# Two more attention heads turned by VectorE and moved by DMA, and a new order on every engine

## The diff under test

Ten heads instead of eight are turned by VectorE and moved; they move in two sets, heads 0 to 7 and heads 8 and 9, each with sixteen DMAs and semaphores of its own that alternate by unit. TensorE transposes two heads instead of four. The PSUM bank that held TensorE's transposed probabilities becomes a third shared bank, and projections, transposes and results take turns in the three. The test for zero rows stays on VectorE as a compare, the product with the inverse goes to GpSimd, and the DMAs that write and spread the share are sent from ScalarE's queue. Most stages with several waits now name another one first. Each engine's list has a new order. The diff, cut to its core:

```diff
-MOVED = 8
+MOVED = 10
...
+HALVES = (0,8), (8,10)
...
-MISC = {"rows": (0, 1), "qk": (0, 1, 0), "out": (1, 1), "v": (0, 1)}
+MISC = {"rows": (0, 2), "qk": (2, 0, 2), "out": (0, 1), "v": (0, 1), "turn": (2, 1)}
...
-        probT_bank = psum("probT_bank")
         values_bank = psum("values_bank")
-        misc_bank = [psum(f"misc_bank{i}") for i in range(2)]
+        misc_bank = [psum(f"misc_bank{i}") for i in range(3)]
...
+        blocks_moved = [[sem(f"blocks_moved{h}{i}") for i in range(2)] for h in range(len(HALVES))]
...
+        def wait_moved(engine, half, u):
+            engine.wait_ge(blocks_moved[half][u.k % 2], 16 * QUADS * QUADS * (u.k // 2 + 1))
...
-            def move_blocks(u, to):
-
+            def move_blocks(u, part):
+
+                half, to = part // QUADS, part % QUADS
+                a, b = HALVES[half]
+                n = TILES * TILES * HEAD
...
-                sync.wait_ge(heads_ready, u.before(1).count(PARTS, 1))
-                sync.wait_ge(blocks_done, u.count(MOVED // PAIR, MOVED // PAIR))
+                sync.wait_ge(blocks_done, u.count(MOVED // PAIR, b // PAIR))
+                sync.wait_ge(heads_ready, u.before(1).count(PARTS, 1 if b <= 2 * GROUP else PARTS))
                 for of in range(QUADS):
-                    sync.dma_start(moved[to * HEAD:(to + 1) * HEAD, of, :],
-                                   blocks[of * HEAD:(of + 1) * HEAD, to, :]).then_inc(blocks_moved[to], 16)
-
...
+                    sync.dma_start(moved[to * HEAD:(to + 1) * HEAD, of, a * n:b * n],
+                                   blocks[of * HEAD:(of + 1) * HEAD, to, a * n:b * n]
+                                   ).then_inc(blocks_moved[half][u.k % 2], 16)
...
                 for stage, role, i in (
-                    (move_blocks, attend, 2), (move_blocks, attend, 0), (move_blocks, attend, 1),
-                    (move_blocks, attend, 3), (write_share, attend, 0), (spread_share, attend, 0),
-                    (store, output, 0),
+                    (move_blocks, attend, 3), (move_blocks, attend, 1), (move_blocks, attend, 0),
+                    (move_blocks, attend, 4), (store, output, 0), (move_blocks, attend, 5), (move_blocks, attend, 7),
+                    (move_blocks, attend, 6), (move_blocks, project, 2),
...
+            def make_share(u, _):
+                pool.wait_ge(nonzero_done, u.count(1, 1))
+                pool.wait_ge(share_rows_done, u.count(1, 0))
+                nc.gpsimd.tensor_tensor(share[:, 0:TILES * HEADS], nonzero[:, :], inverse[:, :], ALU.mult
+                                        ).then_inc(share_done, 1)
...
                 for stage, role, i in (
-                    (add_half, attend, 2), (add_half, attend, 3), (add_rest, attend, 0), (add_half, attend, 4),
-                    (add_half, attend, 5), (add_half, attend, 6), (add_half, attend, 7), (add_rest, attend, 1),
-                    (heads_low, output, 0), (add_half, attend, 8), (add_half, attend, 9), (add_half, attend, 10),
-                    (add_half, attend, 11), (heads_low, output, 1), (invert_deviation, norm, 0),
-                    (add_rest, attend, 2), (add_half, project, 0), (add_half, project, 1),
-                    (add_output_bias, attend, 0),
+                    (add_half, attend, 4), (add_output_bias, attend, 0), (add_half, attend, 5),
+                    (add_half, attend, 6), (add_half, attend, 7), (add_rest, attend, 1), (add_half, attend, 8),
+                    (add_half, attend, 9), (heads_low, output, 0), (add_half, attend, 10), (add_half, attend, 11),
+                    (heads_low, output, 1), (invert_deviation, norm, 0), (add_rest, attend, 2),
+                    (add_half, project, 0), (add_half, project, 1), (add_half, project, 2), (add_half, project, 3), (make_share, attend, 0),
+                    (add_rest, project, 0),
...
+            def write_share(u, _):
+                act.wait_ge(share_rows_done, u.count(1, 1))
+                act.dma_start(share_dram[u.k, :, :, :].rearrange("c a j -> a c j"), share_rows[:, :]).then_inc(share_written, 16)
+
+            def spread_share(u, _):
+
+                act.wait_ge(share_written, u.count(16, 16))
+                act.wait_ge(heads_done, u.before(1).count(PARTS, PARTS))
+                for a in range(QUADS):
+                    row = share_dram[u.k, 0:TILES * HEADS, :, :].rearrange("(g a q) b j -> a g (q b j)", g=GROUPS, a=QUADS)
+                    act.dma_start(sharesT[a * HEAD:(a + 1) * HEAD, :, :],
+                                   row[a:a + 1, :, :].to_broadcast([HEAD, GROUPS, N])).then_inc(share_spread, 16)
...
                 for q in range(TILES):
-                    act.wait_ge(neg_done, u.count(2 * HEADS, 2 * step + q + 1))
+                    if q > 0:
+                        act.wait_ge(neg_done, u.count(2 * HEADS, 2 * step + q + 1))
...
             def copy_probT(u, step):
                 n = step - MOVED
...
+                act.wait_ge(probT_ready, u.count(TURNED, n + 1))
                 act.wait_ge(heads_ready, u.before(1).count(PARTS, PARTS))
-                act.wait_ge(probT_ready, u.count(TURNED, n + 1))
                 nc.scalar.activation(probT[:, n, :, :].rearrange("p a b -> p (a b)"),
-                                     probT_bank[:, :], ACT.Copy).then_inc(act_copy_done, 1)
+                                     misc_bank[MISC["turn"][n]][:, :], ACT.Copy).then_inc(act_copy_done, 1)
...
                 for stage, role, i in (
-                    (exps, attend, 1), (rows_high, project, 1), (exps, attend, 2), (copy_probT, output, 10),
-                    (exps, attend, 3), (exps, attend, 4), (exps, attend, 5), (copy_qk, project, 0),
-                    (load_rows, norm, 0), (exps, attend, 6), (exps, attend, 7), (copy_probT, output, 11),
-                    (copy_qk, project, 1), (heads_high, output, 0), (copy_qk, project, 2), (exps, attend, 8),
-                    (exps, attend, 9), (load_bias, project, 0), (exps, attend, 10), (heads_high, output, 1),
-                    (exps, attend, 11), (copy_probT, attend, 8), (normalise, norm, 0), (normalise, norm, 1),
-                    (copy_probT, attend, 9), (exps, project, 0), (rows_high, norm, 0),
+                    (exps, output, 11), (exps, attend, 0), (normalise, project, 0), (normalise, project, 1),
+                    (copy_probT, output, 10), (exps, attend, 1), (rows_high, project, 0), (load_bias, project, 0),
+                    (rows_high, project, 1), (exps, attend, 2), (exps, attend, 3), (exps, attend, 4),
+                    (write_share, output, 0), (load_rows, norm, 0), (exps, attend, 5), (exps, attend, 6),
+                    (exps, attend, 7), (spread_share, output, 0), (copy_probT, output, 11), (copy_qk, project, 0),
+                    (copy_qk, project, 1), (heads_high, output, 0), (exps, attend, 8), (exps, attend, 9),
+                    (exps, attend, 10), (copy_qk, project, 2), (heads_high, output, 1),
...
             def turn_blocks(u, pair):
-                if pair == 0:
-                    for moves in blocks_moved:
-                        dve.wait_ge(moves, u.before(1).count(16 * QUADS, 16 * QUADS))
+                if u.k == 0 and pair == 0:
+                    dve.wait_ge(vo_low_done, 2)
                 dve.wait_ge(exp_done, u.count(2 * HEADS, 4 * pair + 4))
+                for half, (a, b) in enumerate(HALVES):
+                    if u.k > 0 and PAIR * pair == a:
+                        wait_moved(dve, half, u.before(1))
...
             def find_share(u, _):
                 dve.wait_ge(exp_done, u.count(2 * HEADS, 2 * HEADS))
+                dve.wait_ge(share_done, u.count(1, 0))
                 nc.vector.reciprocal(inverse[:, :], sums[u.k % 2][:, :, :].rearrange("p h q -> p (h q)")).then_inc(guard_done, 1)
                 dve.wait_ge(eighth_done, u.count(GROUPS, GROUPS))
                 nc.vector.tensor_reduce(largest[:, :], guard[u.k % 2][:, :, :, :].rearrange("p h q n -> p (h q) n"), AX.X, ALU.max,
                                         apply_absolute_value=True).then_inc(guard_done, 1)
 
-            def make_share(u, _):
+            def test_guard(u, _):
                 dve.wait_ge(guard_done, u.count(2, 2))
-                nc.vector.scalar_tensor_tensor(
-                    out=share[:, 0:TILES * HEADS], in0=largest[:, :], scalar=0.0, in1=inverse[:, :],
-                    op0=ALU.not_equal, op1=ALU.mult).then_inc(share_done, 1)
+                nc.vector.tensor_scalar(nonzero[:, :], largest[:, :], 0.0, None, ALU.not_equal).then_inc(nonzero_done, 1)
...
-                    (scale_heads, late, 1), (add_value_bias, attend, 0), (add_value_bias, attend, 1),
-                    (negate_scores, attend, 0), (negate_scores, attend, 1), (negate_scores, attend, 2),
-                    (result, late, 0), (negate_scores, attend, 3), (find_share, output, 0), (make_share, output, 0),
```

(100 more changed lines are left out.)

27 lines of the change are left out of this document (8 added, 19 removed).

## The program it belongs to

```python
def attention(h, bias, Wq, Wk, Wv, bv, Wo, bo):
    q, k, v = heads(h @ Wq.T), heads(h @ Wk.T), heads(h @ Wv.T + bv)
    scores = einsum('bqhd,bkhd->bhqk', q, k) * 384 ** -0.5 + bias[:, None]
    row_nonzero = any(scores != 0, axis=-1, keepdims=True)
    p = nan_to_num(softmax(where(row_nonzero, scores, -inf)))
    return einsum('bhqk,bkhd->bqhd', p, v).reshape(b, n, 384) @ Wo.T + bo

h = maximum(layernorm(x), 0);  x = x + attention(h, adj + adj, *layer0)
h = maximum(layernorm(x), 0);  x = x + attention(h, adj, *layer1)
```

## Where the time went without the edit

| | before |
|---|---|
| time, median of three runs | 1526.56 us |
| the profiled execution's own time | 1523.32 us |
| its span in the profile | 1521.5 us |
| granted TensorE clock, mean | 0.99 |
| PE (TensorE matmul) busy | 1442.9 us, 95% |
| DVE (VectorE) busy | 1299.4 us, 85% |
| POOL (GpSimd) busy | 1283.5 us, 84% |
| ACT (ScalarE) busy | 1197.5 us, 79% |
| DMA queue of SyncE (q1), share of the 16 engines' time | 48.8% |

### Profiler output for the unedited kernel

How to read it: one execution, slowest core, us unless ns; L and a number is a source line. 1 busy time by engine, 2 the same in 40 slices (tenths; PEclk the granted TensorE clock), 3 DMA queues, 4 the chain that set the end, 5 groups by cost and what they waited for, 6 DMA issues and landing times.

```text
span 1521.5 us, 43109 instructions
## 1 busy us (share of the span) xinstructions
PE 1442.9 (95%) x13312; PEld 1199.4 (79%) x13312; DVE 1299.4 (85%) x4358; ACT 1197.5 (79%) x3913; POOL 1283.5 (84%) x1674
## 2 busy tenths in 40 slices
PE   5999999999999999999999999999999999999995
PEld 5778787887887887888888878878888878878884
DVE  5888888889888888888888888888888888888883
ACT  5887787887787877888878878877887878878883
POOL 4888888888888888888888888888888888988984
PEclk9999999999999999999999999999999999999997
DMA  5645546546545555556456455465465465564453
GB/s 180 150 98 132 136 121 143 138 119 143 141 124 142 130 129 140 128 132 147 120 141 140 120 138 142 114 145 139 118 146 137 117 141 138 129 151 120 109 134 108
DMA packets 116389, 202.34 MB, mean 133 GB/s; under 512 B 30656, under 2 KB 83392, under 8 KB 116160
## 3 DMA queue, kind: packets, MB, share of 16 engines
q1 hardware_dynamic: 99840, 179.92, 48.8%
q10 hardware_dynamic: 16320, 19.66, 4.3%
HBM read 51.64 MB, written 13.63 MB: 43 GB/s over the span
## 4 chain that ended last, share of the span: by engine, by line
PE 47%; DVE 15%; SPq 12%; issue 8%; POOL 6%; ACT 6%; DMA 5%; DVEq 0%; POOLq 0%; ACTq 0%
PE misc_bank L704 22%; SPq L231 11%; PE values_bank L663 7%; DVE neg L532 7%; PE score_bank L641 6%; PE misc_bank L735 5%; DMA moved<-blocks 4%; PE misc_bank L684 3%; PE probT_bank L653 3%; DVE stats L495 3%; ACT prob L412 2%; POOL headsT_low L334 2%; ACT normed L429 2%; POOL inv_dev L302 2%; DVE blocks L545 2%
## 5 line engine op out<-in xcount | busy, mean ns | idle before, releaser
L412 ACT ACTIVATE prob<-neg,guard 128x256 f32<-128x256 f32 x1536 | 761.0, 498 | 87.6 <-PE probT_bank L653 50.2
L532 DVE CUSTOM_DVE_ANT_0 neg<-score_bank,bias 128x256 f32<-128x256 f32 x1536 | 557.9, 416 | 46.5 <-PE score_bank L641 44.1
L317 POOL TENSOR_TENSOR half<-neg 128x256 f32<-128x256 f32 x768 | 551.4, 740 | 37.7 <-DVE guard L532 26.7
L545 DVE STREAM_TRANSPOSE blocks<-prob 128x1024 f32<-128x1024 f32 x256 | 318.4, 1244 | 80.9 <-ACT prob L412 59.9
L412 ACT ACTIVATION_READ_ACCUMULATOR prob<-neg,guard 128x1 f32 x1536 | 290.5, 189 | 0.0
L324 POOL TENSOR_TENSOR half<-half 128x512 f32<-128x512 f32 x192 | 247.7, 1290 | 18.7 <-POOL half L317 0.4
L334 POOL TENSOR_TENSOR headsT_low<-headsT,headsT_high 128x512 fp32r<-128x512 f32 (+1 forms) x128 | 129.0, 1008 | 116.6 <-ACT headsT_high L452 116.6
L641 PE MATMUL score_bank<-qk 32*128 32x256 f32 x3072 | 220.0, 400 | 5.4 <-DVE guard L532 5.4
L641 PEld LDWEIGHTS score_bank<-qk 32*128 32x128 f32 x3072 | 138.8, 184 | 45.1 <-issue 32.5
L653 PE MATMUL probT_bank<-identity,prob 128*128 128x128 f32 x1024 | 158.0, 277 | 2.1 <-ACT probT L423 1.2
L423 ACT ACTIVATE probT<-probT_bank 128x512 f32<-128x512 f32 x256 | 148.2, 579 | 11.7 <-PE probT_bank L653 11.5
(11 more groups left out here) (89 smaller groups left out, 3625.3 us busy)
## 6 DMA issues: line engine op xcount, KB each, us to landing
moved<-blocks SPq DMA_DIRECT2D x1024, 128.0 KB, 2.5
sharesT<-share_dram SPq DMA_DIRECT2D x256, 96.0 KB, 2.5
out<-rows SPq DMA_DIRECT2D x32, 384.0 KB, 3.0
rows<-x ACTq DMA_DIRECT2D x30, 384.0 KB, 3.1
bias<-adj ACTq DMA_DIRECT2D x30, 256.0 KB, 3.8
share_dram<-share_rows SPq DMA_DIRECT2D x64, 16.0 KB
rows<-x SPq DMA_DIRECT2D x2, 384.0 KB, 6.1
neg<-w0q SPq DMA_DIRECT2D x1, 576.0 KB, 5.6
```

Source lines behind the costliest of these rows:

```text
L317: nc.gpsimd.tensor_tensor(half[:, step % GROUP, :, :], n[:, :, 0:N // 2], n[:, :, N // 2:N], ALU.add).then_inc(half_done, 1)
L412: nc.scalar.activation(prob[:, (u.k * HEADS + step) % PROB, q, :], neg[:, step % NEG, q, :], ACT.Exp, scale=-1.0, bias=guard[u.k % 2][:, s ...
L532: nc.vector.tensor_tensor_reduce(out=neg[:, step % NEG, q, :], in0=score_bank[step % GROUP][:, q * N:(q + 1) * N], in1=bias[u.t % GRAPHS][ ...
L545: nc.vector.transpose(blocks[:, :, pair * n:(pair + 1) * n].rearrange("p a (b i) -> p b a i", i=HEAD), prob[:, at:at + PAIR, :, :].rearran ...
```

## A guess before measuring

The prediction took TensorE, busy for 1442.9 of 1521.5 us, to bound the kernel: 1526.6 - 79 = 1448 us, with some 20 us given back for waits, so 1468 us, range 1442 to 1515 us.

## On the chip

Change in run time: -3.0%.

The changed kernel took 1479.28 us (median of four runs, 1478.08 to 1487.65) where the kernel before took 1525.86 us: a ratio of 0.9704, 95% interval [0.9678, 0.9731], 3% faster. The forecast was 1468 us.

What follows compares the result with a forecast made beforehand.

Steps and rivals of the forecast that it cites:

- 20 of the 79 us: Given back for waits, a third of a microsecond per unit, because VectorE would hardly reach 94% busy.
- The 79 us: TensorE's transposes of probabilities, 158.0 us for four heads, are halved, so about 79 us leave the engine.
- the sum: Whole kernel: 1526.6 - 79 = 1448 us if TensorE kept its share of the span, then some 20 us given back.
- the queue that was taken to fit: SyncE's 32 moves per unit: 10.2 us for the first sixteen, 7 to 10 us for the second, within 22 us.
- The two issue times: On SyncE's queue, 0.58 us for the small write and 0.64 us for a large move, used for the second sixteen.
- a forecast of 1366 at most: VectorE's busy time, from 1299.4 us: 80 us more for a fifth transpose, less the share's 31.8, plus a compare.
- the bound of 19.1: VectorE's compare for the share should cost no more than the reciprocal of that shape, 19.1 us.

## Afterwards

### Why the time was near the forecast, and the reason was not

The forecast said: TensorE, busy for 95% of the span, sets the time; two heads fewer to transpose take about 79 us off it; VectorE and SyncE's queue have room for the work they get; 20 of the 79 us are lost to waits; so 1468 us. The kernel came to 1479.28 us. That the time is near is luck. The 79 us bought nothing that could be measured; the gain came from a shorter way round a loop over several engines, which the sum does not have: VectorE's four turns took 8.49 us from the start of the first to the end of the fourth instead of 9.62; and the queue that was taken to fit took a part of it back.

**TensorE's busy time did not set the time before.** That step failed. With the transposes and copies of heads 8 and 9 left out of the old kernel, and nothing put in their place, TensorE's busy time fell from 1442.9 to 1378.9 us and the time did not move: ratio 1.0009 [0.9993, 1.0024]. In the changed kernel, with the two remaining heads transposed twice, TensorE got 36 us of busy time back, and the ratio to the kernel before was 0.9727 [0.9702, 0.9751] against 0.9704 [0.9678, 0.9731]. So the relief of TensorE, which was the whole of the forecast gain, gave nothing that these runs can measure. (The second run puts back 36 of 64 us; four heads on TensorE in the new lists, without a new wait, were not measured.)

What held the unit before can be read from the chain of waits of the kernel before, in mid-kernel (start, duration, engine and line; one unit and the beginning of the next):

```profile
719.48 0.52 PE misc_bank L684 x3
...
721.58 0.44 PE probT_bank L653 x4
...
727.75 0.44 PE probT_bank L653 x4
728.19 4.26 PE misc_bank L704 x36
732.45 1.12 PE score_bank L641 x16
...
737.81 0.44 DVE headsT L574
...
738.33 0.43 ACT headsT_high L452
...
738.89 0.73 POOL headsT_low L334
...
740.02 0.71 POOL inv_dev L302
...
741.42 0.71 ACT normed L429
...
742.27 0.52 PE misc_bank L684 x3
```

TensorE's piece runs from the transposes of the normalised rows (L684) at 719.48 to the last scores at 733.57, 14.1 us. The other 8.7 us, to 742.27, go through VectorE's scores and scaled heads, ScalarE's copy, GpSimd's low part and deviations, and ScalarE's normalise, back to the next L684. In those 8.7 us TensorE has other work, heads 8 and 9 among it; only two of its four transposed heads (L653) stand in the chain. Take the other two out, and TensorE waits longer: with them left out, its wait for the normalised rows rose from 26.9 to 53.6 us. So a TensorE that was 95% busy was one piece of a loop, and the two heads lay outside that piece.

The Trainium skill says in "Perfetto Trace Analysis", section "Identifying the Most-Contended Engine", that the busy share of matmuls is not a good measure of how close a kernel is to the roofline, because pipelined instructions look smaller in the trace. No run here tests that. They show a second reason for care: 64 us less of busy time moved nothing, because the work stood outside the loop.

**A second loop held the unit at the same length.** The buffer of turned blocks is used anew each unit: VectorE turns eight heads, two at a time, SyncE's queue issues the moves, and the next first turn waits until they have landed. Three of VectorE's turns in the kernel before, the first and the fourth of a unit and the first of the next:

```profile
700.77 1.25 DVE L545 STREAM_TRANSPOSE blocks<-prob 128x1024 f32<-128x1024 f32 x1 [0.24 <-DMA moved<-blocks]
...
709.02 1.25 DVE L545 STREAM_TRANSPOSE blocks<-prob 128x1024 f32<-128x1024 f32 x1 [0.63 <-ACT prob L412]
...
723.53 1.25 DVE L545 STREAM_TRANSPOSE blocks<-prob 128x1024 f32<-128x1024 f32 x1 [0.17 <-DMA moved<-blocks]
```

The fourth turn ends at 710.27, the sixteen issues run to 720.52, and the next first turn starts at 723.53, 22.8 us after the one before. With eight of the sixteen moves left out, the old kernel took 1510.34 us, 1.0% less; with TensorE's two heads left out besides, 1509.08 us. So shortening the loop of moves is worth 16 us and no more while the loop over normalise stands.

**The gain came from a shorter way round these loops; that the new lists made it is shown in part.** The first loop no longer holds the unit: TensorE's part of the chain that ended last is 3%, 47% before. In the changed kernel TensorE no longer waits for normalised rows once a unit. Summed waits before the change:

```profile
PE misc_bank L684 <- ACT normed L429: 26.9, 64, 10.3
```

and after it, where the few that are left include two long ones of over 10 us:

```profile
PEld misc_bank L701 <- ACT normed L442: 14.7, 5, 10.4
...
PE misc_bank L701 <- ACT normed L442: 12.9, 2, 10.4
```

Normalise now runs at the start of ScalarE's list, and TensorE reaches it after other work. VectorE's turns stand closer together, too, and so shortened the second loop. Added up from the starts and ends of single turns and moves in the traces, as means over the same 48 units in mid-kernel (us):

| | four turns | then until the first move | moves, landing, next first turn | unit |
|---|---|---|---|---|
| kernel before | 9.62 | 0.08 | 13.33 | 23.04 |
| changed kernel | 8.49 | 0.82 | 12.92 | 22.23 |
| changed, two of VectorE's statistics between the third and the fourth turn | 9.53 | 0.22 | 12.84 | 22.60 |
| changed, twelve of the second set's sixteen moves left out | 8.46 | 0.03 | 13.01 | 21.50 |

A unit is 0.81 us shorter after the change, 52 us in 64 units at mid-kernel's pace; the measured gain is 47 us. The turns give 1.13 us of it, the moves with their landing 0.41, and 0.74 are lost because the queue starts late. That the place of the turns matters was shown by order alone: with the two statistics of 0.5 us each put between the third and the fourth turn, at the same work, the changed kernel took 1502.91 us, so 21 of its 47 us were gone by the ratios. The rest is exclusion: TensorE's relief gave nothing, leaving out half the moves made the old kernel 1.0% faster, and the order of the waits, put back alone, gave 0.9717 [0.9684, 0.9750], no difference that could be resolved. What the place of normalise, the two sets of moves, the third shared bank and the share's new route are each worth was not settled: a run with eight heads in the new lists took 1871.95 us, since TensorE stood waiting at the transposes that were put back, and one with the share back on SyncE's queue 2014.94 us, since the share came late behind the moves. Neither prices the piece that it was meant for.

**SyncE's queue did not fit, and took back as much as was gained.** The forecast gave the second sixteen moves, which carry 32 KB each instead of 128, 7 to 10 us, and called the sum a fit. The two issue times that it named, 0.58 and 0.64 us, give 9.3 to 10.2 us; no row gave 7. Measured, an issue and the gap behind it take 0.63 us at either size, so 32 moves and half a store come to an estimated 20.6 of the 22.2 us of a unit. The size was near the upper end of the forecast; that such a queue has room is the step that failed. The turns in the timeline of VectorE after the change, the first of a unit, three more, and the first of the next:

```profile
720.74 1.25 DVE L559 STREAM_TRANSPOSE blocks<-prob 128x1024 f32<-128x1024 f32 x1
...
725.66 3.49 DVE L559 STREAM_TRANSPOSE blocks<-prob 128x1024 f32<-128x1024 f32 x3
...
742.10 1.25 DVE L559 STREAM_TRANSPOSE blocks<-prob 128x1024 f32<-128x1024 f32 x1
```

and the queue in the chain of waits of the same unit:

```profile
729.33 0.59 SPq L239
...
729.97 0.02 SPq L237
...
739.62 2.38 DMA moved<-blocks
```

The fourth turn ends at 729.15, but the queue is on the last move of the second set until 729.92; only then the first set begins (L237 is its wait), its last move is issued at 739.62 and lands at 742.00, and the next first turn follows at 742.10. With twelve of the second set's sixteen moves left out, the kernel took 1432.18 us, 0.9355 [0.9340, 0.9371] of the old one, 47 us under the changed kernel. The last row of the table says where: the late start is gone, 0.03 instead of 0.82 us, while the turns and the way from the first move to the next first turn are within 0.1 us. So what those moves had cost was their place in the queue, and not a slower landing of the others.

The Trainium skill says in "DMA: Bandwidth & Descriptors", section "Issuing engines are not separate DMA queues", that issuing from several engines saves only the time to initiate a DMA, which is usually small relative to the DMA itself. For one move the trace agrees, 0.59 us of issue beside 2.4 us to landing. But the moves of a unit overlap, one issued every 0.63 us, and the issues themselves stand in a row: they fill an estimated 93% of a unit of one queue.

**VectorE** stayed under its bound: 1320.4 us busy against a forecast of 1366 at most. Its compare cost 13.2 us, under the bound of 19.1. **GpSimd**, which the forecast left out, is the next to look at: its part of the chain that ended last went from 6% to 29% with the change, and to 50% with the twelve moves left out.

### What to carry to other kernels

A busy share of 95% says that an engine has little idle time, not that its work sets the time. Before counting a saving on it, follow the chain of waits through one whole unit and ask whether the work to be removed stands in it; leaving that work out in a run is a cheap way to know. Count DMA issues per unit as you count busy time: issues do not show in the busy time of an engine, and yet a queue full of them can be the next limit. Here transfers of a quarter of the size took as long to issue.

### What the runs showed of the hardware that was not expected

A move between partitions of SBUF took the same 0.59 us of SyncE's queue (median), and 0.04 us between two, with 128 KB and with 32 KB; the landing took 2.4 and 2.3 us.

ScalarE issued the four DMAs of 96 KB that spread the share beside its exponentials. In one unit of the changed kernel, from the timeline of ScalarE and its queue, they took 0.34 to 0.54 us each, and the exponentials went on every 0.5 us:

```profile
704.57 0.50 ACT L428 ACTIVATE prob<-neg,guard 128x256 f32<-128x256 f32 x1
704.90 0.45 ACTq L411 DMA_DIRECT2D sharesT<-share_dram  x1
...
705.07 0.50 ACT L428 ACTIVATE prob<-neg,guard 128x256 f32<-128x256 f32 x1
```

They were not free in every unit. The copy behind them in ScalarE's list (L436) came late where the issues outlasted the exponentials, as here:

```profile
590.69 0.59 ACTq L411 DMA_DIRECT2D sharesT<-share_dram  x1
591.39 0.60 ACT L436 ACTIVATE probT<-misc_bank 128x512 f32<-128x512 f32 x1 [0.65 <-issue]
```

ScalarE sat idle before that copy for 44.9 us in 44 places with no other engine to wait for (11.2 of them in one), most of them right behind the last issue.
